# A two-layer graph network on one core: other slots and another start for the rows fetched one by one

## What was changed

Four things, all about the single rows. In the first layer they begin with the third turn; in the first two turns the fourth gather of group 15 is GpSimd's. Of the 128 rows ScalarE takes 60 and SyncE 68 (before 68 and 60), in both layers. ScalarE reads its row numbers one slot earlier and issues rows in slots 1 to 12 (before 2 to 14); SyncE's are in slots 5 to 15 as before. The first layer's list of row numbers is read after the first eight groups are kept instead of before, into another place, and ScalarE waits for the stored table before its turns. `EXTRA` is 0, so that `SINGLE` is 128 and the parts that depend on it do nothing new.

```diff
-BY_ACT = shares(0, [(1, {2: 6, 3: 6, 4: 6, 5: 6}), (6, {7: 7, 8: 6, 9: 6, 10: 6}), (11, {12: 7, 13: 6, 14: 6})])
-BY_SP = shares(68, [(5, {5: 6, 6: 5, 7: 6, 8: 5}), (9, {9: 6, 10: 5, 11: 6, 12: 5}), (13, {13: 6, 14: 5, 15: 5})])
+EXTRA = 0
+SINGLE = P + EXTRA
+BY_ACT = shares(0, [(0, {1: 6, 2: 6, 3: 6, 4: 6}), (5, {6: 6, 7: 6, 8: 6, 9: 6}), (10, {11: 6, 12: 6})])
+BY_SP = shares(60, [(5, {5: 6, 6: 6, 7: 6, 8: 6}), (9, {9: 6, 10: 6, 11: 6, 12: 6}), (13, {13: 7, 14: 7, 15: 6})])
...
         act.dma_start(d.REL.rearrange("(k t) e -> t k e", k=2), rel_16[:, :, :]).then_inc(s.rel_stored, 16)
-        load_fetched(act, z, d, s.idx_row[0], s.idx_row_in)
         for g in range(RING + 1):
...
-                by_rows = g % FETCH == FETCH - 1
-                to = s.place[0] if by_rows else got[:, g % RING, :, :]
+                to = s.place[0] if g % FETCH == FETCH - 1 else got[:, g % RING, :, :]
+                by_rows = g % FETCH == FETCH - 1 and g > FETCH
                 for j in range(QUAD - by_rows):
...
             i = RING * odd + k
+            if isinstance(it, int) and it < 2:
+                if i == FETCH - 1:
+                    sp.wait_ge(s.idx_row_in, LISTS)
+                    sp.wait_ge(s.t0_stored, 16 * s.t0_parts)
+                return
             if i == 5:
-                if isinstance(it, int) and it == 0:
-                    sp.wait_ge(s.idx_row_in, 32)
-                    sp.wait_ge(s.t0_stored, 16 * s.t0_parts)
-                    sp.wait_ge(s.x_kept, RING)
                 sp.wait_ge(msg_done, p * z.G + m * FETCH + RING)
...
         row_regs = [act.alloc_register(f"fetch0a_{n}") for n in range(FETCHES)]
+        act.wait_ge(s.x_kept, RING)
+        load_fetched(act, z, d, s.idx_row[0], s.idx_row_in)
...
             i = RING * odd + k
+            if isinstance(it, int) and it < 2:
+                if i == FETCH - 1:
+                    act.wait_ge(s.idx_row_in, LISTS)
+                return
             if i == 1:
-                if isinstance(it, int) and it == 0:
-                    act.wait_ge(s.idx_row_in, 32)
-                    act.wait_ge(s.t0_stored, 16 * s.t0_parts)
                 act.wait_ge(msg_done, p * z.G + m * FETCH + RING)
...
+        act.wait_ge(s.t0_stored, 16 * s.t0_parts)
         act.sem_inc(s.kv_stored, STORED)
...
-                    dve.wait_ge(gathered[k], p * (z.NPAIR * TWO - 64) + m * TWO + 64 + 48 * odd)
-                    if by_rows:
-                        dve.wait_ge(s.rows_in[0], p * (z.NPAIR * ROWS) + m * ROWS + ROWS)
+                    first = isinstance(it, int) and it == 1
+                    dve.wait_ge(gathered[k], p * (z.NPAIR * TWO - 48) + m * TWO + (128 if first else 80 + 48 * odd))
+                    if by_rows and not first:
+                        dve.wait_ge(s.rows_in[0], p * ((z.NPAIR - 1) * ROWS) + m * ROWS)
...
             i = RING * odd + k
+            if i == 0 and isinstance(it, int) and it == 0:
+                act.wait_ge(s.idx_row_in, 2 * LISTS)
             if i == 1:
-                if isinstance(it, int) and it == 0:
-                    act.wait_ge(s.idx_row_in, 64)
                 act.wait_ge(msg_done, p * z.G + m * FETCH + RING)
```

More of the change, by code:

```diff
@@ L44 @@
 FETCH = 2 * RING
-ROWS = 16 * P
 TWO = 16 * (2 * QUAD - 1)
@@ L58, in shares @@
     return loads, rows
-BY_ACT = shares(0, [(1, {2: 6, 3: 6, 4: 6, 5: 6}), (6, {7: 7, 8: 6, 9: 6, 10: 6}), (11, {12: 7, 13: 6, 14: 6})])
-BY_SP = shares(68, [(5, {5: 6, 6: 5, 7: 6, 8: 5}), (9, {9: 6, 10: 5, 11: 6, 12: 5}), (13, {13: 6, 14: 5, 15: 5})])
+EXTRA = 0
+SINGLE = P + EXTRA
+BY_ACT = shares(0, [(0, {1: 6, 2: 6, 3: 6, 4: 6}), (5, {6: 6, 7: 6, 8: 6, 9: 6}), (10, {11: 6, 12: 6})])
+BY_SP = shares(60, [(5, {5: 6, 6: 6, 7: 6, 8: 6}), (9, {9: 6, 10: 6, 11: 6, 12: 6}), (13, {13: 7, 14: 7, 15: 6})])
 FETCHES = 25
+LISTS = 32 * (1 + (EXTRA > 0))
+ROWS = 16 * SINGLE
 def sizes(n_nodes, n_edges):
@@ L675, in fetch_rows @@
         a, b = loads[i]
-        eng.reg_load(regs[0:b - a], idx_row[0:1, bass.ds(m * P + a, b - a)])
+        eng.reg_load(regs[0:b - a], idx_row[0:1, bass.ds(m * SINGLE + a, b - a)])
     if i in rows:
@@ L680, in fetch_rows @@
             at = eng.snap(regs[lane - base], min_val=0, max_val=table.shape[0] - 1)
-            eng.dma_start(place[lane:lane + 1, QUAD - 1, :], table[bass.ds(at, 1), :]).then_inc(rows_in, 16)
+            j, part = (QUAD - 1, lane) if lane < P else (QUAD - 2, lane - EXTRA)
+            eng.dma_start(place[part:part + 1, j, :], table[bass.ds(at, 1), :]).then_inc(rows_in, 16)
 def load_fetched(eng, z, d, idx_row, idx_row_in):
[L687 to L693, removed]
+    head, last = (z.NPAIR - 1) * FETCH * GE, z.NPAIR - 1
+    to = idx_row[0:1, 0:z.NPAIR * SINGLE].rearrange("o (m p) -> o m p", p=SINGLE)
+    groups = d.src[0:head].rearrange("(o m g p j) -> o m g p j", o=1, g=FETCH, p=P, j=QUAD)[:, :, FETCH - 1, :, :]
+    final = d.src[z.E - GE:z.E].rearrange("(o p j) -> o p j", o=1, j=QUAD)
+    for a, b, j in ((0, P, QUAD - 1), (P - EXTRA, P, QUAD - 2))[:1 + (EXTRA > 0)]:
+        at = (QUAD - 1 - j) * EXTRA + a
+        eng.dma_start(to[:, 0:last, at:at + b - a], groups[:, :, a:b, j],
+                      allow_slow_non_contiguous=True).then_inc(idx_row_in, 16)
+        eng.dma_start(to[:, last, at:at + b - a], final[:, a:b, j],
+                      allow_slow_non_contiguous=True).then_inc(idx_row_in, 16)
 def turn_of(it):
@@ L811, in gpsimd @@
                 pool.sem_inc(s.pool_go, 1)
-                by_rows = g % FETCH == FETCH - 1
-                to = s.place[0] if by_rows else got[:, g % RING, :, :]
+                to = s.place[0] if g % FETCH == FETCH - 1 else got[:, g % RING, :, :]
+                by_rows = g % FETCH == FETCH - 1 and g > FETCH
                 for j in range(QUAD - by_rows):
-                    pool.indirect_dma_start(to[:, j, :], None, d.T0,
-                                            bass.IndirectOffsetOnAxis(ap=s.idx[:, g, j:j + 1], axis=0)
+                    n = P - EXTRA if by_rows and j == QUAD - 2 else P
+                    pool.indirect_dma_start(to[0:n, j, :], None, d.T0,
+                                            bass.IndirectOffsetOnAxis(ap=s.idx[0:n, g, j:j + 1], axis=0)
                                             ).then_inc(gathered[g % RING], 16)
@@ L1225, in gpsimd @@
                 for j in range(QUAD - by_rows):
-                    pool.indirect_dma_start(to[:, j, :], None, d.T1,
-                                            bass.IndirectOffsetOnAxis(ap=s.idx[:, g, j:j + 1], axis=0)
+                    n = P - EXTRA if by_rows and j == QUAD - 2 else P
+                    pool.indirect_dma_start(to[0:n, j, :], None, d.T1,
+                                            bass.IndirectOffsetOnAxis(ap=s.idx[0:n, g, j:j + 1], axis=0)
                                             ).then_inc(gathered[g % RING], 16)
@@ L1253, in slot @@
                 if isinstance(it, int) and it == 0:
-                    sp.wait_ge(s.idx_row_in, 64)
+                    sp.wait_ge(s.idx_row_in, 2 * LISTS)
                     sp.wait_ge(s.kv_stored, p_all * (z.NW * STORED) + STORED)
@@ L1484, in build @@
         raw_end = RING * QUAD * D
-        s.acc = [sb("acc0", [P, max(z.NPAD, QUAD * 2 * D + z.NPAIR * P)]), sb("acc1", [P, max(z.NPAD, raw_end + RING * QUAD * ACC0, QUAD * ROW0 + z.NPAIR * P)])]
-        assert QUAD * ROW0 + z.NPAIR * P <= raw_end
+        s.acc = [sb("acc0", [P, max(z.NPAD, QUAD * 2 * D + z.NPAIR * SINGLE)]), sb("acc1", [P, max(z.NPAD, raw_end + RING * QUAD * ACC0, QUAD * ROW0 + z.NPAIR * SINGLE)])]
+        assert QUAD * ROW0 + z.NPAIR * SINGLE <= raw_end
         s.raw_x = s.acc[1][:, 0:raw_end].rearrange("p (g j c) -> p g j c", g=RING, j=QUAD)
@@ L1494, in build @@
             s.place.append(room[:, 0:QUAD * cols].rearrange("p (j c) -> p j c", j=QUAD))
-        s.idx_row = [s.room_e[0:1, 0:z.NPAIR * P],
-                     s.acc[0][0:1, QUAD * cols:QUAD * cols + z.NPAIR * P].bitcast(I32)]
+        s.idx_row = [s.acc[1][0:1, QUAD * ROW0:QUAD * ROW0 + z.NPAIR * SINGLE].bitcast(I32),
+                     s.acc[0][0:1, QUAD * 2 * D:QUAD * 2 * D + z.NPAIR * SINGLE].bitcast(I32)]
         s.w_kvq = sb("w_kvq", [D + 1, 3 * D])
```

## What the kernel has to compute

```python
# layer 0: attention with 4 heads
h = (x @ W).reshape(N, HEADS, HEAD_DIM)
e = leaky_relu(a_src[src] + a_dst[dst], SLOPE)
e = exp(e - segment_max(e, dst)[dst])
out = segment_sum((e / segment_sum(e, dst)[dst])[:, :, None] * h[src], dst)
x = layernorm(x + ln(x + (out + gat_bias) @ proj_W.T + proj_b))
# layer 1: 8 heads, with edge features
score = exp(clip((K_h[src] * Q_h[dst] / sqrt(D) * E).sum(-1), -5, 5))
h_out = segment_sum(V_h[src] * score, dst) / (segment_sum(score, dst) + 1e-6)
x = layernorm(x + h_out)
```

## Baseline

| | before |
|---|---|
| median of 3 runs | 2108.22 us (2107.86 to 2111.05) |
| profiled execution | 2104.09 us |
| its span in the trace | 2102.2 us |
| GpSimd busy | 1551.3 us, 74% |
| gathers of the first layer (L815, without those of slot 15) | 748, 706.7 us busy, 945 ns each |
| gathers of the second layer (L1226, likewise) | 780, 738.0 us busy, 946 ns each |
| TensorE, VectorE, ScalarE busy | 1457.0, 1408.0, 526.7 us |

### Profiler output for the unedited kernel

One profiled execution on the slowest core, in us unless ns is written; L12 is line 12 of the kernel. 1 busy time (PEld: TensorE's weight loads), 2 busy tenths in 40 slices (PEclk: granted clock), 3 DMA queues, 4 the chain that ended last, 5 costly groups with the idle time before them and its releaser, 6 DMA issues. The chain is left out here.

```text
span 2102.2 us, 47405 instructions
## 1 busy us (share of the span) xinstructions
PE 1457.0 (69%) x8315; PEld 1357.1 (65%) x8315; DVE 1408.0 (67%) x4403; ACT 526.7 (25%) x1453; POOL 1551.3 (74%) x1643
## 2 busy tenths in 40 slices
PE   6444444444444444444469988998998998988997
PEld 6444444444444444444468988988988987988986
DVE  5566666666676576576566776776776776776776
ACT  3222322322223223223211222222222222222222
POOL 7677777777777777777567777777777777777775
PEclk8555555555555555555555555555555555555555
DMA  8343333343333433433266555555555555555553
GB/s 168 73 82 82 78 82 77 77 83 77 83 78 75 86 74 75 86 75 75 62 134 158 151 151 159 151 150 159 151 151 159 151 150 159 150 151 160 150 156 95
DMA packets 243348, 244.08 MB, mean 116 GB/s; under 512 B 109047, under 2 KB 216263, under 8 KB 243015
## 3 DMA queue, kind: packets, MB, share of 16 engines
q0 software_dynamic: 65520, 124.09, 25.9%
q1 hardware_dynamic: 157250, 104.15, 19.6%
q10 hardware_dynamic: 20245, 12.96, 2.3%
HBM read 227.05 MB, written 13.96 MB: 115 GB/s over the span
## 5 line engine op out<-in xcount | busy, mean ns | idle before, releaser
L1226 POOL DMA_INDIRECT room_t<-T,idx x780 | 738.0, 946 | 261.0 <-issue 234.2
L815 POOL DMA_INDIRECT got<-T,idx x748 | 706.7, 945 | 236.8 <-issue 220.9
L949 PE MATMUL bank<-hot,msg 128*100 128x40 f32 x1664 | 323.0, 370 | 489.7 <-DVE msg L1081 489.7
L949 PEld LDWEIGHTS bank<-hot,msg 128*100 128x100 f32 x1664 | 293.1, 282 | 505.2 <-DVE msg L1081 505.2
L1333 PE MATMUL bank<-w_e,attr_t 97*128 97x96 f32 x1664 | 413.8, 430 | 8.9 <-DVE got L1385 7.2
L1333 PEld LDWEIGHTS bank<-w_e,attr_t 97*128 97x128 f32 x1664 | 376.4, 331 | 19.7 <-issue 19.1
L1343 PE MATMUL bank<-hot,msg 128*104 128x40 f32 x1664 | 320.9, 368 | 38.4 <-DVE msg L1417 36.1
L1343 PEld LDWEIGHTS bank<-hot,msg 128*104 128x104 f32 x1664 | 309.4, 291 | 57.1 <-DVE msg L1417 56.0
L1319 PE MATMUL bank<-cst,room_e 128*96 128x128 f32 x832 | 222.0, 422 | 9.0 <-DMA room_e<-in_edge_attr_dram 4.8
L1381 DVE TENSOR_TENSOR got<-room_t,bank 128x384 f32<-128x384 f32 x195 | 107.1, 549 | 142.7 <-DMA room_t<-T,idx 108.0
L1270 ACT ACTIVATE bank<-sc_c 128x32 f32<-128x32 f32 x208 | 41.8, 201 | 612.6 <-DVE sc_c L1392 579.0
(11 more groups left out here) (170 smaller groups left out, 1744.0 us busy)
## 6 DMA issues: line engine op xcount, KB each, us to landing
dst_b<-REL SPq DMA_DIRECT2D x416, 120.0 KB
room_e<-in_edge_attr_dram SPq DMA_DIRECT2D x208, 192.0 KB
acc<-T ACTq DMA_DIRECT2D x884, 0.4 KB
acc<-T ACTq DMA_DIRECT2D x884, 0.8 KB
acc<-T SPq DMA_DIRECT2D x780, 0.4 KB
room_t<-T,idx POOLq DMA_INDIRECT x780
acc<-T SPq DMA_DIRECT2D x780, 0.8 KB
got<-T,idx POOLq DMA_INDIRECT x748
```

What stands on the lines that cost most here:

```text
L815: pool.indirect_dma_start(to[:, j, :], None, d.T0, bass.IndirectOffsetOnAxis(ap=s.idx[:, g, j:j + 1], axis=0)).then_inc(gathered[g % RING] ...
L949: ins = pe.matmul(ps_acc[0:ACC0, 0:WIN], msg[:, n % PAR, j, :], hot[:, n % HOTS, j, :], start=(j == 0), stop=(j == QUAD - 1))
L1226: pool.indirect_dma_start(to[:, j, :], None, d.T1, bass.IndirectOffsetOnAxis(ap=s.idx[:, g, j:j + 1], axis=0)).then_inc(gathered[g % RING] ...
```

## Measured

New time over old: 0.9948, so faster.

| | before | changed |
|---|---|---|
| median of the runs compared | 2111.05 us (5 runs, 2107.86 to 2112.07) | 2099.38 us (5 runs, 2096.44 to 2100.40) |
| ratio of the runs, 95% interval | | 0.9948 (0.9933 to 0.9962) |
| profiled execution, its span | 2104.09, 2102.2 us | 2100.40, 2098.5 us |
| GpSimd busy | 1551.3 us | 1555.2 us |
| gathers outside slot 15, first and second layer | 748 at 945 ns, 780 at 946 ns | 748 at 947 ns, 780 at 949 ns |

The change took 11.7 us, 0.52%, with an interval of 8 to 14 us.

What follows compares the result with a forecast made beforehand. The prediction took GpSimd, issuing gathers one after another, to bound the kernel through both edge phases. Its terms, -8.2 + 1.25 - 0.7 - 0.6 - 1.9 = -10.2 us, gave 2098 us, range 2094.5 to 2103.

Steps and rivals of the forecast that it cites:

- The whole wait to go: -8.2: First pair of turns: without single rows there, GpSimd's whole wait for VectorE to free a buffer goes, -8.2 us.
- The layer may start 0.7 earlier: First layer's start: taking the index list off ScalarE's path before the first kept rows may start GpSimd about 0.7 us earlier.
- In steady pairs an earlier end of ScalarE's share is worth nothing: Steady pairs: the single rows' late landing costs VectorE but not GpSimd, so ending ScalarE's share earlier gains nothing.
- 0.6 and 1.9 at the two ends: Last group of each layer: of 2.56 and 2.76 us waiting for single rows, 0.6 and 1.9 us are saved.
- The way to slower: Second layer: SyncE's eight extra rows a pair delay its loads, 38 us less the 10 gained, 2136 us; slower: 0.04.

## Afterwards

### Why the prediction was right, and which of its terms were mis-sized

**The main cause.** GpSimd issues gathers without a break through both layers, one every 1.25 us, so only what makes it stand still, or what comes after its last gather, can change the time. The largest of these was its wait of 8.2 us after group 15. GpSimd stood until VectorE freed a buffer, VectorE stood 5.9 us for a window load, and SyncE had issued that load late. SyncE's issues ahead of it, in the kernel before:

```profile
80.55 0.33 SPq L844 DMA_DIRECT2D win<-DT  x1
85.83 2.36 SPq L681 DMA_DIRECT2D acc<-T  x6
88.33 0.34 SPq L842 DMA_DIRECT2D dst_b<-REL  x1
88.86 0.33 SPq L844 DMA_DIRECT2D win<-DT  x1
```

From one window load to the next are 8.3 us. The issuing of six single rows takes 2.36 us of them. For 4.95 us before that (80.88 to 85.83) SyncE issues nothing; there its program has only the reading of 22 row numbers into registers. In all it had issued 28 single rows ahead of this load since 66.98, which took 10.9 us. No run parts the issuing from the reading, or SyncE's rows from ScalarE's: all were taken out together. With the new shares and slots put into the kernel before, and nothing else changed, the stretch without an issue was 2.0 us and GpSimd's wait 8.2 us all the same, so the wait doesn't need the long stretch.

With the single rows taken out of the first two turns, and slots, shares and list left as they were, the wait was gone and the kernel took 2099.38 us against 2105.92 for the kernel before beside it, ratio 0.9964 (0.9950 to 0.9978): 6.5 us less, where 7.9 of wait minus 1.25 for the added gather make 6.6. This is the larger half of the 11.7 us.

**The ends of the layers.** With the new slots alone, and the single rows still in the first two turns, the kernel took 2102.58 us against 2108.29 for the kernel before beside it, ratio 0.9973. From the first layer's last gather to the second layer's first took 22.6 us instead of 24.6, and from the last gather to the end 15.2 instead of 17.1: 3.9 us together, inside the measured 2.3 to 8.9. In the kernel before, at the end of the first layer:

```profile
1037.47 0.94 POOL L815 DMA_INDIRECT acc<-T,idx  x1 [0.30 <-issue]
...
1039.06 1.82 ACTq L681 DMA_DIRECT2D acc<-T  x5
...
1041.97 0.17 DVE L1051 TENSOR_TENSOR sc_a<-acc,bank 128x16 f32<-128x16 f32 x1 [2.56 <-DMA acc<-T]
...
1061.88 0.94 POOL L1226 DMA_INDIRECT room_t<-T,idx  x1 [23.46 <-DVEq L1357]
```

ScalarE issued its last five rows after GpSimd's last gather, and VectorE's last group waited for them. With ScalarE's rows ending two slots earlier, this group begins 2.6 to 2.7 us after the last gather in four traces; in the four with the old slots it was 4.5 to 5.2.

Five quantities from the GpSimd timeline of eight traces, in us; the wait has the usual gap of 0.30 in it. The list of row numbers is read late (after the first eight groups are kept) in the rows that say so and in both of "changed", and early, as before, in the others:

| kernel | first gather at | wait after group 15 | between the layers | after the last gather | span |
|---|---|---|---|---|---|
| before | 47.17 | 8.22 | 24.41 | 17.0 | 2102.2 |
| before, second trace | 48.89 | 8.12 | 24.61 | 17.08 | 2104.0 |
| new slots alone | 50.31 | 8.24 | 22.57 | 15.19 | 2101.0 |
| no rows in two turns alone | 49.86 | 0.30 | 25.09 | 17.37 | 2098.9 |
| no rows in two turns, list late | 45.68 | 3.81 | 25.13 | 16.87 | 2098.9 |
| changed, but list early | 50.45 | 0.30 | 22.55 | 15.05 | 2095.4 |
| changed | 46.10 | 3.98 | 22.73 | 15.09 | 2098.5 |
| changed, second trace | 46.98 | 0.66 | 22.64 | 15.12 | 2091.4 |

The times of the first gather and of the wait differ by up to 3 us between traces of the same kind. Means by kind: the first gather is at 49.3 us with the list early and 46.3 with it late, -3.1; the wait is 8.2 with rows and an early list, 2.8 in the three without rows and with a late list, -5.4; the added gather +1.25; between the layers 24.8 and 22.6, -2.2; after the last gather 17.1 and 15.1, -2.0. The sum is -11.4; measured were -11.7 (2099.38 against 2111.05) and -11.8 (2094.16 against 2105.92).

Step by step:

- "The whole wait to go: -8.2." The single rows were its cause, but the term was too large: the three traces without them and with the list late keep 3.8, 4.0 and 0.7 us of wait. The prediction added this term and the earlier start of GpSimd as if they didn't touch each other. They do: GpSimd can't fetch group 16 before VectorE has finished group 8, and in the five traces without the rows VectorE finished it at 88.49, 89.15 and 86.55 us with the list late, at 88.50 and 89.30 with it early. GpSimd's first gather is at 45.7 to 47.0 us with the list late and at 49.9 and 50.5 with it early. So most of its head start became waiting. The prediction also priced the rows that leave the first turn and not the list that enters it: VectorE stood 2.1, 2.1 and 0.4 us for a window load in the three traces with the list late, for none in the two with it early.
- "The layer may start 0.7 earlier." Right in kind, too small: 3.1 us in the mean. The trace at hand showed a late start of 1.0 us; four more traces of kernels with the early list showed 3.8, 5.0, 4.4 and 5.1, since ScalarE spends over 3 us on issuing the list ahead of the first rows.
- The two errors belong together and nearly cancel: predicted were -8.2 and -0.7, found -5.4 and -3.1. That their sum held so well was luck. With the list early instead of late the ratio to the kernel before was 0.9944 instead of 0.9948, and with the old slots 0.9964 both times, so the move of the list is worth nothing that was measured.
- "In steady pairs an earlier end of ScalarE's share is worth nothing." Held. With the new slots VectorE's 38.9 us of waiting for single rows in the second layer vanished and its waits for gathers grew by 65.7 us, at the same gather spacing (1.2513 and 1.2505 us).
- "0.6 and 1.9 at the two ends." The second held (2.0), the first was 2.2. The bound was the 2.56 us that VectorE waited for a single row at the first layer's end. The prediction kept a quarter, holding that ScalarE's work on the nodes stood behind it. That work held nothing back: from the last group's first VectorE operation to the second layer's first gather are 19.9 us in seven of the eight traces, old slots or new, and 20.2 in one. That ScalarE's rows in slots 13 and 14 had delayed the node work too is likely, but no run shows it by itself.
- The way to slower, SyncE's eight extra rows a pair delaying the second layer's loads, did not come: VectorE waits once, 2.7 us, for a window load in the second layer of the changed kernel, before once 2.8.

**The two traces that differ by 3.7 us.** The gathers of the second layer lie 1.2510 us apart in the first trace of the kernel before ((2085.20 - 1061.88) / 818) and 1.2537 in that of the changed kernel. Over the 1,607 gathers that hides about 4 us of the gain. It belongs to the execution: a second trace of the changed kernel has 1.2507, and the changed kernel with its list early 1.2514. The medians are what the change is worth.

The Trainium skill, "DMA: Bandwidth & Descriptors", section "Issuing engines are not separate DMA queues", says that spreading DMAs over issuing engines saves only the time it takes to issue them, usually small beside the DMA. No run here shows what spreading alone saves. That one issue is small this trace bears out: the window load's issue takes 0.33 us, and from its start at 88.86 to VectorE's next operation at 91.49 are 2.6 us. What counted was the sum of 28 issues, and the reading of their row numbers, ahead of one load.

### What to carry to other kernels

Work put on an engine that is almost idle still delays what that engine issues afterwards. In front of every small DMA on a queue ask whose load stands behind it, above all in the first turns, where nothing has run ahead yet. Where one engine is saturated, price a change by that engine's idle gaps and by what follows its last instruction: here 73 us of VectorE's waits for single rows (37.8 and 35.2 us in the two layers of the first trace), nearly all in the steady turns, were worth nothing, and the last wait of each layer, 2.56 and 2.76 us of them, brought 2.2 and 2.0. Two gains ahead of the same wait don't add: an engine that starts earlier and then meets another one's pace stands for most of what it gained. The same page of the Trainium skill has as a rule (section "Rules for kernel authors") to issue a DMA early and wait for it late. At the two ends of these layers the trace agrees: with ScalarE's last rows two slots earlier the two ends were 3.9 us shorter in the trace with the new slots alone.

### What the runs showed of the hardware that was not expected

- The spacing of GpSimd's gathers of 128 rows differs between executions of one program: 1.2537 us and 1.2507 us in the second layer in two traces of the changed kernel. Over 1,607 gathers that is 0.2% of the time, a third of the gain studied here, so one trace of each kernel does not size such a change.
- A load of a list in 4-byte pieces (1,536 row numbers picked out of every fourth edge, and 128 more) is dear where it is issued. ScalarE spends 0.95 us and then 1.38 to 3.44 us on issuing its two parts in the first layer. SyncE's four stores of a table took 5.1 to 5.9 us of issuing in the five traces where they follow the list by 0.1 to 1.3 us, and 2.3 to 2.9 us in the three where the list is read later.
- SyncE stands without issuing for a long and uneven time where its program reads row numbers into registers and does nothing else but register arithmetic. In the kernel before it issued nothing for 2.3 us ahead of the rows at 66.98 and for 4.95 us ahead of those at 85.83, both times for 22 numbers. Why the second takes longer is not shown.
- The same program starts its first gathers up to 1.7 us apart (47.17 and 48.89 us for the kernel before), from the preparation ahead of it: ScalarE begins to issue the list at 39.71 and at 41.43 us.
